# Three of eight tiles transposed by VectorE and a DRAM buffer instead of TensorE

### Which function is being tuned?

```python
def fake_quant(x, scale, zp):
    q = jnp.clip(jnp.round(x / scale + zp), 0.0, 255.0)
    return (q - zp) * scale

def attn(x1, x2, ...):
    return jnp.matmul(fake_quant(x1, s1, z1), fake_quant(x2, s2, z2))

def ffn(x, weight, weight_scale, bias):
    return jnp.einsum('bsi,oi->bso', x, weight * weight_scale) + bias

x = x + jnp.tanh(g_xattn[0]) * attn(layernorm(x), ctx_4096, ...)
x = x + jnp.tanh(g_ffn[0]) * ffn(layernorm(x), weight, weight_scale, bias)
```

### What does the change do?

The normalised rows of tiles 3, 6 and 7 are turned in four steps. VectorE transposes 32x32 blocks within each group of 32 partitions, four DMAs write the result to a DRAM buffer with the groups exchanged, one DMA reads it back to SBUF, and `keep_high` and `keep_low` read it there instead of in PSUM. The bias of all four tiles of the first batch is added behind `add_ffn`; before it was three of the four. Some steps of VectorE's list change places, `check_w` above all.

```diff
-    LATE_BIAS = TPB - 1
+    LATE_BIAS = TPB
+    BLOCK = 32
+    GROUPS = P // BLOCK
+    BY_BLOCKS = (3, 6, 7)
+    turned = nc.dram_tensor("turned", [len(BY_BLOCKS), GROUPS, BLOCK, GROUPS, KT * BLOCK], fp32, kind="Internal").ap()
...
+        def blocks(t):
+            return rowsT[:, :] if t < TPB else ctx_raw[:, t - TPB, :]
+        def columns(t):
+            return columns_first[:, :] if t < TPB else ctx_raw[:, t - TPB - 2, :]
...
 SyncE
-            for t in range(NT - 1):
+            def turn_blocks(t):
+                n = BY_BLOCKS.index(t)
+                sp.wait_ge(blocks_ready, n + 1)
+                for g in range(GROUPS):
+                    rows = blocks(t)[g * BLOCK:(g + 1) * BLOCK, :].rearrange("j (a f) -> j a f", a=GROUPS)
+                    sp.dma_start(turned[n, :, :, g, :].rearrange("a j f -> j a f"), rows).then_inc(turned_out[n], 16)
+            def load_columns(t):
+                n = BY_BLOCKS.index(t)
+                sp.wait_ge(turned_out[n], 16 * GROUPS)
+                sp.dma_start(columns(t), turned[n].rearrange("a j g f -> (a j) (g f)")).then_inc(columns_in[n], 16)
+            turn_blocks(3)
+            load_columns(3)
+            for t in range(TPB):
+                store(t)
+            turn_blocks(6)
+            load_columns(6)
+            turn_blocks(7)
+            load_columns(7)
+            for t in range(TPB, NT - 1):
                 store(t)
...
 GpSimd
             centre_ctx(1, 3)
+            x_root(7)
             add_bias(0)
-            x_root(7)
...
 ScalarE, keep_high
+                elif t in BY_BLOCKS:
+                    act.wait_ge(columns_in[BY_BLOCKS.index(t)], 16)
+                    nc.scalar.copy(by_k(n_hi, t), columns_by_k(t)).then_inc(hi_ready, 1)
...
 VectorE
+            def transpose_blocks(t):
+                dve.wait_ge(norm_ready, norm_count(t))
+                nc.vector.transpose(blocks(t).rearrange("p (a k i) -> p a k i", a=GROUPS, k=KT),
+                                    norm[:, t % 2, :].rearrange("p (k a j) -> p a k j", a=GROUPS, k=KT)).then_inc(blocks_ready, 1)
 keep_low
+                elif t in BY_BLOCKS:
+                    dve.wait_ge(hi_ready, t + 2)
+                    nc.vector.tensor_tensor(by_k(n_lo, t), columns_by_k(t), by_k(n_hi, t), ALU.subtract).then_inc(lo_ready, 1)
...
             add_ffn(0)
+            transpose_blocks(3)
             x_statistics(4)
...
             x_statistics(7)
+            check_zeros()
+            check_w(0)
             keep_low(3)
+            check_w(1)
             add_ffn(2)
+            check_w(2)
             keep_xT(6)
...
             keep_low(4)
+            transpose_blocks(6)
             add_attention(7)
             y_statistics(7)
-            check_zeros()
-            check_w(0)
             keep_low(5)
-            check_w(1)
+            transpose_blocks(7)
+            check_w(3)
             add_ffn(4)
-            check_w(2)
-            check_w(3)
+            check_w(4)
+            check_w(5)
             keep_low(6)
-            check_w(4)
+            check_w(6)
             add_ffn(5)
-            check_w(5)
-            check_w(6)
+            check_w(7)
             keep_low(7)
-            check_w(7)
             add_ffn(6)
...
 TensorE
-            ffn(2, lambda: transpose_behind(3))
+            ffn(2)
...
-            ffn(5, lambda: transpose_behind(6))
+            ffn(5)
-            ffn(6, lambda: transpose_behind(7))
+            ffn(6)
```

More of the change, by code:

```diff
@@ L53, in ctx_q_count, with yT_count @@
         return POOL_CENTRED0.index(k) + 1 if b == 0 else len(POOL_CENTRED0) + k + 1
+    def yT_count(t):
+        return NH * (t + 1 - sum(n < t for n in BY_BLOCKS))
     def norm_count(t):
@@ L140, in aT_pairs, with by_k, columns_by_k @@
             return aT[:, t % SLOTS, :, :].rearrange("p (j r) m -> p j r m", r=PAIR)
+        columns_first = sb("columns_first", [P, D], fp32)
         def yT_banks(t):
-            return att_bank if t in (TPB + 1, TPB + 3) else yT_bank
+            return att_bank if t == TPB + 1 else yT_bank
+        def blocks(t):
+            return rowsT[:, :] if t < TPB else ctx_raw[:, t - TPB, :]
+        def columns(t):
+            return columns_first[:, :] if t < TPB else ctx_raw[:, t - TPB - 2, :]
+        def by_k(rows, t):
+            return rows[:, t % SLOTS, :, :].rearrange("p k (g i) -> p k g i", g=GROUPS)
+        def columns_by_k(t):
+            return columns(t).rearrange("p (g k i) -> p k g i", g=GROUPS, k=KT)
         att_banks = (att_bank, yT_bank, ffn_bank, att_bank, yT_bank, att_bank, spare_bank, ffn_bank)
@@ L178, in gated_quant_matmul_ffn_kernel @@
         hi_ready, lo_ready, y_bias_ready = sem("hi_ready"), sem("lo_ready"), sem("y_bias_ready")
+        blocks_ready = sem("blocks_ready")
+        turned_out = [sem(f"turned_out{t}") for t in BY_BLOCKS]
+        columns_in = [sem(f"columns_in{t}") for t in BY_BLOCKS]
         ffn_done, out_ready = sem("ffn_done"), sem("out_ready")
@@ L400, in normalise @@
                 act.wait_ge(y_beta_ready, t + 1)
-                if t > 1:
-                    act.wait_ge(yT_ready, NH * (t - 1))
+                if t - 2 in BY_BLOCKS:
+                    act.wait_ge(blocks_ready, BY_BLOCKS.index(t - 2) + 1)
+                elif t > 1:
+                    act.wait_ge(yT_ready, yT_count(t - 2))
                 for cols in ((half(0), half(1)) if t == 0 else (slice(0, D),)):
@@ L411, in keep_high @@
                         nc.scalar.copy(k_half(n_hi[:, t % SLOTS], h), yT_banks(t)[:, half(h)]).then_inc(hi_ready, 1)
+                elif t in BY_BLOCKS:
+                    act.wait_ge(columns_in[BY_BLOCKS.index(t)], 16)
+                    nc.scalar.copy(by_k(n_hi, t), columns_by_k(t)).then_inc(hi_ready, 1)
                 else:
-                    act.wait_ge(yT_ready, NH * (t + 1))
+                    act.wait_ge(yT_ready, yT_count(t))
                     nc.scalar.copy(n_hi[:, t % SLOTS, :, :].rearrange("p k m -> p (k m)"), yT_banks(t)[:, :]).then_inc(hi_ready, 1)
```

### What did one profiled run look like?

One profiled execution on the slowest core, in us unless ns is written; L12 is line 12 of the kernel. 1 busy time (PEld: TensorE's weight loads), 2 busy tenths in 40 slices (PEclk: granted clock), 3 DMA queues, 4 the chain that ended last, 5 costly groups with the idle time before them and its releaser, 6 DMA issues.

```text
span 111.0 us, 1752 instructions
## 1 busy us (share of the span) xinstructions
PE 104.2 (94%) x658; PEld 58.2 (52%) x658; DVE 80.0 (72%) x132; ACT 53.2 (48%) x50; POOL 56.0 (50%) x69
## 2 busy tenths in 40 slices
PE   2999989979899999999999999999999999999980
PEld 2998854334446446446455444454464554643660
DVE  0666688378898897993508039889999999999230
ACT  4007898877894674999987000336361030030000
POOL 3235728232592208979999960222079999100000
PEclk9999999999999999999999999999999999999999
DMA  2799999999999999600404044000000310040441
GB/s 85 259 314 422 422 407 410 404 412 412 407 412 409 401 416 398 255 3 3 177 12 195 0 189 189 0 0 3 0 0 6 130 59 0 0 189 0 189 148 50
DMA packets 6489, 21.62 MB, mean 195 GB/s; under 512 B 848, under 2 KB 1104, under 8 KB 6480
## 3 DMA queue, kind: packets, MB, share of 16 engines
q1 hardware_dynamic: 6336, 21.50, 49.1%
q10 hardware_dynamic: 144, 0.00, 0.1%
HBM read 17.31 MB, written 4.19 MB: 194 GB/s over the span
## 4 chain that ended last, share of the span: by engine, by line
PE 72%; DMA 12%; SPq 6%; DVE 3%; ACT 2%; issue 2%; POOL 1%; DVEq 0%
PE spare_bank L733 25%; PE ffn_bank L733 19%; DMA ctx_raw<-ctx_kv 12%; PE yT_bank L707 5%; PE ffn_bank L778 5%; PE att_bank L716 4%; SPq L212 4%; PE ffn_bank L716 3%; PE yT_bank L716 3%; PE spare_bank L716 3%; PE yT_bank L778 2%; PE att_bank L707 2%; SPq L204 1%; DVE y L504 1%; ACT ctx_u L383 1%
## 5 line engine op out<-in xcount | busy, mean ns | idle before, releaser
L316 POOL TENSOR_TENSOR y<-y,bias_g 128x1024 f32<-128x1024 f32 x8 | 21.6, 2715 | 0.0
L383 ACT ACTIVATE ctx_u<-ctx_raw,par,inv 128x1024 uint8<-128x1024 f32 x15 | 18.3, 1232 | 1.6 <-DMA ctx_raw<-ctx_kv 1.6
L404 ACT ACTIVATE norm<-y,y_beta,y_alpha 128x1024 f32<-128x1024 f32 (+1 forms) x9 | 10.2, 1144 | 15.6 <-POOL y_beta L295 15.6
L303 POOL TENSOR_SCALAR ctx_q<-ctx_u,nzero 128x1024 bf16<-128x1024 uint8 x12 | 13.4, 1116 | 4.9 <-ACT ctx_u L383 3.1
L561 DVE SCALAR_TENSOR_TENSOR w_differs<-w,w_raw 128x1024 uint8<-128x1024 f16 x8 | 14.7, 1852 | 0.0
L733 PE MATMUL spare_bank<-w,n_hi 128*128 128x512 f16 x64 | 14.6, 379 | 0.0
L733 PE MATMUL spare_bank<-w,n_lo 128*128 128x512 f16 x64 | 14.6, 379 | 0.0
L292 POOL TENSOR_TENSOR y_alpha<-y_var,neg_half 128x1 f32<-128x1 f32 x8 | 4.4, 548 | 19.7 <-DVE y_var L508 19.7
L465 DVE BATCH_NORM_STATS2 x_stats<-y 128x6 f32<-128x512 f32 x16 | 10.3, 682 | 4.8 <-DMA y<-x 4.8
L716 PE MATMUL att_bank<-ctx_q,aT 128*128 128x512 bf16 x48 | 12.2, 380 | 0.9 <-DVE ctx_q L498 0.7
L514 DVE BATCH_NORM_STATS2 y_stats<-y 128x6 f32<-128x512 f32 x16 | 10.3, 684 | 1.0
(11 more groups left out here) (79 smaller groups left out, 151.2 us busy)
## 6 DMA issues: line engine op xcount, KB each, us to landing
ctx_raw<-ctx_kv SPq DMA_DIRECT2D x16, 512.0 KB, 14.3
w_raw<-w_t SPq DMA_DIRECT2D x8, 512.0 KB, 15.8
y<-x SPq DMA_DIRECT2D x7, 512.0 KB, 15.8
out<-y SPq DMA_DIRECT2D x7, 512.0 KB, 2.6
y<-x SPq DMA_DIRECT2D x2, 256.0 KB, 3.1
bias_g<-bias SPq DMA_DIRECT2D x1, 512.0 KB, 16.7
out<-y SPq DMA_DIRECT2D x1, 256.0 KB, 2.0
out<-y SPq DMA_DIRECT2D x2, 128.0 KB, 2.0
```

Source lines behind the costliest of these rows:

```text
L303: nc.gpsimd.tensor_scalar(ctx_q[:, k, :], ctx_u8[:, k, :], nzero2[:, :], 1.0, ALU.add, ALU.mult).then_inc(ctx_q_pool, 1)
L316: nc.gpsimd.tensor_tensor(y[:, t, :], y[:, t, :], bias_g[:, :], ALU.add).then_inc(y_bias_ready, 1)
L383: nc.scalar.activation(ctx_u8[:, k, :], ctx_raw[:, k, :], ACT.Identity, bias=zero2, scale=inv2[:, :]).then_inc(ctx_u8_ready, 1)
L404: nc.scalar.activation(norm[:, t % 2, cols], y[:, t, cols], ACT.Identity, bias=y_beta[:, t:t + 1], scale=y_alpha[:, t:t + 1]).then_inc(nor ...
```

### What were the times without the change?

| | before |
|---|---|
| time, median of 3 runs | 113.25 us (113.04 to 113.57) |
| profiled execution, its own time | 112.8 us |
| its span | 111.0 us |
| TensorE (PE) busy | 104.2 us, 94% |
| VectorE (DVE) busy | 80.0 us, 72% |
| ScalarE (ACT) busy | 53.2 us, 48% |
| GpSimd (POOL) busy | 56.0 us, 50% |
| share of the chain that ended last | PE 72%, DMA 12%, SP's queue 6%, DVE 3% |
| granted TensorE clock | 1.00 over the whole span |

### Faster or slower?

Change in run time: +1.9%.

The changed kernel takes 115.4 us (median of 4 runs, 115.12 to 115.52) against 113.15 us before: a ratio of 1.0186, 95% interval 1.0146 to 1.0226. It is slower, where faster was forecast. Ratios leave disturbed executions out, so an interval can rest on fewer executions than ran.

A forecast was written before the change was run, and what follows sets the result against it. TensorE was taken as the bound; sparing 3 x 0.87 us alone would make 110.6 us, but VectorE's end at 99.3 us lets the last product start only 1.1 us earlier, not 2.6: 112.1 us, range 110.9 to 113.6.

The forecast's parts named there:

- TensorE is the bound: TensorE bounds from about 29 us; three transposed tiles fewer, 0.87 us each, would alone start the last product at 97.9 us.
- A block transpose takes about 1.2 us on VectorE: Three block transposes move to VectorE, each estimated at about 1.2 us from other 128x1024 passes.
- The hops through DRAM, some 7 us, are hidden: Two DMA hops per tile; tile 3's blocks ready near 41.5 us, wanted near 53; tile 6's 78.4 and 90.6.
- Nothing delays the next attention tiles: With the late bias, add_ffn(3) starts near 61.3 us instead of 65.74, and the next attention tiles are not delayed.
- near 61.3: Forecast start of add_ffn(3) in us, before at 65.74, which was 4.43 us behind GpSimd's bias.
- VectorE bounds the end: Tile 7's block transpose ends near 85.1 us; five checks, two add_ffn and two keep_low behind it take most of the gain.
- GpSimd has a start on its bias adds while VectorE waits, so I take 99.3: At VectorE's end, the last keep_low was put at 99.3 us, below the sum's 99.6 to 100.6.
- The forecast's own sum: VectorE's end: the earlier list, 83.66 to 100.39 us, less one check of 1.2 to 2.2 us, gives 99.6 to 100.6.
- GpSimd's lead: At VectorE's end, GpSimd gets a start on its bias adds while VectorE waits; the last keep_low was taken as 99.3 us.
- The way to slower that the prediction named: Block transposes take twice the estimate, both keep_low 2.2 us beside bias adds; last product near 101.8 us, total 114.5 us.

### Why was the prediction wrong?

The main cause: VectorE now turns tiles 6 and 7, reaches the end of its list later, and has checks of w there, slowed by GpSimd's bias adds, ahead of the two `keep_low` that TensorE needs. With `keep_low(6)` moved ahead of two of these checks and `keep_low(7)` ahead of three, and only the order of VectorE's list altered, the kernel took 111.76 us (0.983 of the kernel before) instead of 115.4 (1.0186 of it). With the order left as it was and GpSimd's adds for the second batch cut to one column, it took 112.06 us (0.9873).

- TensorE is the bound and is spared 0.87 us for each tile turned elsewhere. In the changed kernel TensorE bounded the end no longer: its share of the chain that ended last fell from 72% to 33%. With VectorE's list reordered the second products of tiles 5 to 7 ran back to back again.
- A block transpose takes about 1.2 us on VectorE. It held: 1.24 us and twice 1.25.
- The hops through DRAM, some 7 us, are hidden. For tiles 6 and 7 it held: 7.23 and 7.45 us, and with the same hops and VectorE's list reordered, TensorE waited for neither. For tile 3 it was missed: 11.07 us, which cost TensorE 0.22 us, and in the traces of three variants that turn tile 3 alike 10.9 to 12.3 us, which cost it 0.07 to 1.42.
- Nothing delays the next attention tiles. This was missed. VectorE is 1.2 us later there, and GpSimd's roots come later. Then GpSimd's two passes that centre context blocks took 4.23 us beside VectorE's passes, where two such passes took 2.21 us before. The last context block came late, and TensorE waited 0.75 us. With VectorE's list reordered and tile 3 given back to TensorE this wait was gone, and the time was 111.41 us, the same within the intervals as with the list reordered alone. `add_ffn(3)`, which no longer waits for GpSimd, started at 63.69 us, not near 61.3, but nothing waited for it.
- VectorE bounds the end. This was the right mechanism, wrongly sized, and this is the step that failed: "GpSimd has a start on its bias adds while VectorE waits, so I take 99.3", the time at which the last `keep_low` was to end. It ended at 102.40 us, 3.1 us later. Of this, 0.6 us is a later start of this trace, and 1.2 us is later arrival: the last block transpose ended at 86.88 us, not 85.1, largely from TensorE's two early waits of 0.75 and 0.22 us. The other 1.3 us is that the list behind it took 15.5 us. The forecast's own sum gave 14.5 to 15.5 for it, and 14.2 was taken, for GpSimd's lead. The lead was worth nothing: the list took what it took before (16.7 us) less one undisturbed check of 1.2. GpSimd's adds, begun at 84.28 us instead of 82.46, ran to 95.55, where they had ended at 94.69 before. So they stood beside every check in front of `keep_low(6)`, and with these adds cut to one column the three checks fell from 8.77 us to 3.61. Neither term alone accounts for the 3.1 us. The last product started at 102.98 us, where 99.4 was forecast.
- The sum asked only when the last product could start. It never set `keep_low(6)` against its own need: TensorE wanted it at 95.63 us and had it at 97.78. This first wait is what the trace shows, but curing it is not enough: with `keep_low(6)` alone moved ahead of two checks, TensorE waited 3.30 us for `keep_low(7)` instead, and the ratio to before was 1.0115.
- The way to slower that the prediction named was a double-length transpose and two slow `keep_low`. Neither came: both `keep_low` ran behind the adds, in 1.21 and 1.22 us. The checks were slow in their place.

The slow rows and the quick ones differ in what they read. Beside the second batch's adds, a check (w in fp16 and in fp32, both in SBUF) took 2.17 to 3.36 us in the changed kernel; with these adds cut, 1.18 to 1.22; `add_ffn`, with one operand in PSUM, took 1.27 us beside them too. The Trainium skill's page "SBUF — State Buffer", section "Who interferes with whom", says that a VectorE instruction with two SBUF inputs contends with a GpSimd instruction that reads SBUF, and one with at most one SBUF input, outside the 2-port modes, does not. The trace agrees, with these numbers. It is not always VectorE that is slow: with its list reordered, tile 3's `keep_low` took 1.24 us, and GpSimd's small step beside it 1.38 us instead of 0.34.

The granted clock fell to the 1.2 GHz level behind the wait, and 16 matmuls took 5.15 us instead of 3.45. It looks like the cause and isn't: an execution of the changed kernel at full clock took 115.52 us.

### What carries over to other kernels?

When work moves from the bound engine to another, write down for each step the bound engine waits on when it is wanted and when the other engine's list gets there, with durations as they are beside the neighbours that will run then; the average duration, or the alone one, is not enough. Work that nobody waits for, such as a check, belongs behind every step that somebody does wait for: here the order alone was worth about 3.6 us (115.4 against 111.76). And after taking one wait away, look for the next step on the same list, since it may be just as late.

### What did the runs show of the hardware?

- A pass with two SBUF operands on VectorE, 1.2 us alone, took 2.16 to 3.38 us beside GpSimd's bias adds of the second batch, in every trace that has such a pair. That holds for `keep_low` too, once its input has moved from PSUM to SBUF: 1.21 us from PSUM, 2.16 us from SBUF beside these adds. Beside GpSimd's earlier passes it varied: tile 3's `keep_low` from SBUF took 1.24 to 3.03 us in four traces.
- VectorE's transpose of a 128x1024 fp32 tile by 32x32 blocks took 1.25 us beside the same adds, and 1.24 and 1.25 us with GpSimd idle: the adds did not slow it.
- From the end of the block transpose to ScalarE's first use, the way through DRAM took 7.23 us for tile 6 (80.18 to 87.41) and 7.45 us for tile 7 (86.88 to 94.33); the 128 KB writes landed in 2.3 us in the median, the 512 KB reads in 3.7. Tile 3's took 11.07 us (41.99 to 53.06): its writes, issued while the loads were still running, landed in 5.1 us in the median.
